# Gated cross attention and mixture of experts: router over all tiles beside eight shared groups, rows gathered by token list

**Profiler page.** The page is one execution under the profiler, slowest core; times in us unless marked ns, Lnnn a source line. Parts: engine busy times, 40 slices in busy tenths (PEclk is TensorE's granted clock), DMA queues, the critical chain, the costliest instruction groups (busy, mean ns, idle before and its releaser), DMA issues.

```text
span 1166.8 us, 31809 instructions
## 1 busy us (share of the span) xinstructions
PE 979.6 (84%) x10399; PEld 821.0 (70%) x10400; DVE 662.4 (57%) x1475; ACT 635.1 (54%) x1505; POOL 317.8 (27%) x440
## 2 busy tenths in 40 slices
PE   3787778787787778712999999999999998999997
PEld 2565555565565556511899899899899897888886
DVE  4788888888888888823432332332332332555455
ACT  2766666666666666601655555555555554544542
POOL 5244444444444444330000000000000002345433
PEclk9989999989999999855999999999999999999999
DMA  4333223223333332115211111111111103334333
GB/s 133 112 115 102 94 94 97 92 87 97 99 99 99 99 96 88 51 45 177 79 42 54 48 42 54 48 41 54 51 39 54 53 27 100 100 100 126 119 106 100
DMA packets 84089, 96.71 MB, mean 83 GB/s; under 512 B 9416, under 2 KB 77648, under 8 KB 84048
## 3 DMA queue, kind: packets, MB, share of 16 engines
q1 hardware_dynamic: 73296, 75.01, 20.6%
q0 software_dynamic: 6144, 16.79, 4.5%
q10 hardware_dynamic: 4608, 4.37, 1.2%
HBM read 60.74 MB, written 35.39 MB: 82 GB/s over the span
## 4 chain that ended last, share of the span: by engine, by line
PE 44%; DMA 4%; DVE 3%; issue 1%; SPq 1%; ACT 1%; ACTq 1%; POOL 0%; DVEq 0%; POOLq 0%
PE ps L83 14%; PE ps L85 14%; PE ps L84 14%; DMA xg<-xnt_dram 2%; PE ps L1125 1%; DMA out<-og 1%; DMA b_sb<-in_b 1%; DVE og L1089 1%; SPq L888 0%; DVE cg L1086 0%; DVE cg L1081 0%; ACTq L930 0%; SPq L873 0%; ACT a L972 0%; ACT a_h L978 0%
## 5 line engine op out<-in xcount | busy, mean ns | idle before, releaser
L949 ACT ACTIVATE a<-ps,b_sb 128x256 f32<-128x256 f32 x312 | 130.5, 472 | 159.3 <-PE ps L85 156.8
L403 ACT ACTIVATE p<-ps,mx 128x128 f32<-128x128 f32 x512 | 144.0, 398 | 121.9 <-DVE mx L484 121.9
L83 PE MATMUL ps<-xbt_h,w_h 128*128 128x256 f16 x624 | 171.0, 274 | 4.6 <-DVE xbt_l L1041 4.6
L84 PE MATMUL ps<-xbt_l,w_h 128*128 128x256 f16 x624 | 171.0, 274 | 0.0
L85 PE MATMUL ps<-xbt_h,w_l 128*128 128x256 f16 x624 | 171.0, 274 | 0.0
L83 PE MATMUL ps<-w_h,a_h 128*128 x624 | 170.1, 273 | 0.1
L84 PE MATMUL ps<-w_l,a_h 128*128 x624 | 170.1, 273 | 0.0
L85 PE MATMUL ps<-w_h,a_l 128*128 x624 | 170.1, 273 | 0.0
L914 POOL COPY ig<-pos_all 128x1 uint32 (+1 forms) x64 | 8.7, 179 | 516.8 <-DMA ydisp<-og 452.6
L1041 DVE TENSOR_TENSOR xbt_l<-ps,xbt_h 128x512 f16<-128x512 f32 x39 | 27.0, 691 | 209.0 <-ACT xbt_h L954 209.0
L1045 DVE TENSOR_TENSOR a_l<-a,a_h 128x2048 f16<-128x2048 f32 x39 | 89.4, 2292 | 83.9 <-ACT a_h L958 83.9
(11 more groups left out here) (195 smaller groups left out, 2765.6 us busy)
## 6 DMA issues: line engine op xcount, KB each, us to landing
stage<-in_w SPq DMA_DIRECT2D x32, 512.0 KB, 3.6
xb<-xdisp SPq DMA_DIRECT2D x39, 256.0 KB, 2.7
ydisp<-og SPq DMA_DIRECT2D x39, 256.0 KB, 2.2
xs<-in_x SPq DMA_DIRECT2D x32, 128.0 KB, 2.1
cs<-in_ctx SPq DMA_DIRECT2D x32, 128.0 KB, 2.1
xr<-in_x SPq DMA_DIRECT2D x32, 128.0 KB, 2.1
x_dram<-x SPq DMA_DIRECT2D x32, 128.0 KB, 3.5
xnt_dram<-xnt SPq DMA_DIRECT2D x32, 128.0 KB, 1.7
```

The costliest lines, as they stand in the source:

```text
L83: eng.matmul(out, stationary[0], moving[0], start=start, stop=False)
L84: eng.matmul(out, stationary[0], moving[1], start=False, stop=False)
L403: ins = act.activation(p[par][:, n, :], ps[:, g, i * P:(i + 1) * P], ACT.Exp, bias=mx[par][:, n:n + 1])
L949: ins = act.activation(a32[:, f * R:(f + 1) * R], h_ps(f), ACT.Silu, scale=1 / WSCALE, bias=b1_sb[:, bass.ds(own_e * FB + f, 1)])
```

**Timings so far.**

- time, median of 3 (lowest to highest): 1167.44 us (1167.31 to 1167.47)
- profiled execution, its own time: 1168.58 us
- span of the profile: 1166.8 us
- TensorE (PE) busy: 979.6 us, 84%
- VectorE (DVE) busy: 662.4 us, 57%
- ScalarE (ACT) busy: 635.1 us, 54%
- GpSimd (POOL) busy: 317.8 us, 27%

**Reference program.**

```python
# x, ctx: (32, 128, 256) f32, so 4,096 tokens in 32 tiles of 128 rows
x = x + tanh(g_xattn) * attention(layernorm(x), ctx, ctx)   # 16 heads of 16
h = layernorm(x).reshape(4096, 256)
probs = softmax(h @ Wg)                       # 8 experts
vals, idx = top_k(probs, 2); weights = vals / (sum(vals) + 1e-9)
y = sum over the 2 experts e of weights * (silu(h @ W1[e] + b1[e]) @ W2[e] + b2[e])   # 256 -> 1024 -> 256
y = y + 0.1 * (silu(h @ Ws1 + bs1) @ Ws2 + bs2)             # shared expert, every token
out = x + tanh(g_ffn) * y
```

**Change tried.**

- The router leaves the attention steps. These keep only the logits (`logits`); the second block chooses the experts of all 32 tiles at once (`choose`, `place`) and writes token numbers to per-expert lists (`tdisp`, 64 indirect writes of 128 words). Normed rows are stored as they are (`xrow`), and each expert step gathers its 256 rows by token list.
- The second block has 55 blocks: 8 shared groups, 39 expert steps, 8 shared groups. The front groups add the shared part to `x2_dram`. Each back block also combines the gathered rows of one front group (two units a block).
- Attention: the lists of all engines are reordered, a tile's transposes and weighted sums move into the step of its scores, the projections two steps ahead; `SPARE_MM` and the rank matmuls go; `p` and `pt` are single and lie in the unused part of the weight buffers. Twenty weight chunks (4 shared, 16 expert) are split in attention, the other 16 beside the front groups.

```diff
-NDUMMY = E
+NFRONT = NG // 2
+NBACK = NG - NFRONT
+NBLK = NG + NSTEP
+SCHUNK = 4
+EARLY = E * KB // 2 * 2
-SPARE_MM = 10
...
 # attention, TensorE, step t
+                b = t
+                if live(b, NB):
+                    pe.wait_ge(qk_ready, b + 1)
+                    wait(pe, pt_ready, GRP * (b - 1) + GRP)
...
...
+                if live(t, NB):
+                    turn(t, 0)
...
+                if live(t, NB):
+                    turn(t, 1)
...
+                if live(t, NB):
+                    attend(t, 0, par)
+                    turn(t, 2)
...
-                    for _ in range(SPARE_MM):
-                        pe.matmul(t0, wa[0][:, WV, 0, 0:P], acts[1 - par][0][:].rearrange("p n k -> p (n k)"),
-                                  start=True, stop=True)
...
 # attention, GpSimd
-                    for k in range(TOPK):
-                        pool.indirect_dma_start(
-                            out=v["xdisp"], out_offset=bass.IndirectOffsetOnAxis(pos[1 - par][:, k:k + 1], 0),
-                            in_=xn2[1 - par][:], in_offset=None).then_inc(scattered[1 - par], 16)
...
 # second block, GpSimd
+            pool.wait_ge(list_ready, 1)
+            for n in range(NB):
+                for k in range(TOPK):
+                    pool.indirect_dma_start(
+                        out=v["tdisp"], out_offset=bass.IndirectOffsetOnAxis(pos_list[:, n, k:k + 1], 0),
+                        in_=token_no[:, n:n + 1], in_offset=None).then_inc(listed[n % 2], 16)
+            pool.wait_ge(null_stored, 16)
             pool.wait_ge(rows_ready, 1)
+            def step(j, par, inner):
+                b = j + 2
+                if is_expert(b):
+                    wait(pool, xbt_mm, b - NFRONT - 1)
+                    wait_apart(pool, spare, tokg_loaded[par], 16 * half(b - NFRONT, par) + 16)
+                    for i in range(GB):
+                        pool.indirect_dma_start(
+                            out=xb[par][:, i, :], out_offset=None, in_=v["xrow"],
+                            in_offset=bass.IndirectOffsetOnAxis(tokg[par][:, i:i + 1], 0)).then_inc(xb_loaded[par], 16)
...
+            for u in range(2 * NBACK):
+                g = u // 2 if u % 2 == 0 else NFRONT + u // 2
+                wait(pool, yg_used, u - 1)
                 for k in range(n):
                     pool.indirect_dma_start(
+                        out=yg[u % 2][:, k, :], out_offset=None, in_=v["ydisp"],
...
 # second block, VectorE: choose() ahead of block 0's low half, place() behind it,
 # pads, step_tables and gates behind blocks 1, 2 and 3
+            def choose():
+                logits = v["logits"][:]
+                then(dve.tensor_reduce(lmax, logits, AX, ALU.max))
...
+            def place():
+                dve.wait_ge(rank_mm, 1)
...
+                dve.tensor_copy(pos_list[:], pick).then_inc(list_ready, 1)
...
 # second block, SyncE, ahead of the first expert step
+                    sp.wait_ge(table_ready, 1)
+                    sp.wait_ge(padded, 16 * (E + 1))
+                    for i in range(2):
+                        sp.wait_ge(listed[i], 16 * TOPK * NB // 2)
+                    tokens(sp, NFRONT, 0)
```

More of the change, by code:

```diff
@@ L66, in half, with steps @@
     return b // 2 if isinstance(b, int) else (b - par) // 2
[L69 to L77, removed]
+def steps(eng, first, loops, last, body):
+    at = first
+    for lo, hi, kind in loops:
+        for t in range(at, lo):
+            body(t, t % 2, None)
+        with eng.Fori(lo, hi - 1, 2) as t:
+            body(t, lo % 2, kind)
+            body(t + 1, (lo + 1) % 2, kind)
+        at = hi
+    for t in range(at, last + 1):
+        body(t, t % 2, None)
 def three(eng, out, stationary, moving, start, stop):
@@ L185, in attention @@
         mx = two("mx", [P, NH])
-        p = two("p", [P, NH, P])
-        bias32, bias_l = (p[i][0:2, 0:4 * D // P, :].rearrange("r h k -> r (h k)") for i in range(2))
+        LATE_AT = EARLY * F
+        late = [tile[:, LATE_AT:] for tile in (*v["w1_hl"], *v["w2_hl"])]
+        PB, TB = NH * P * 4, 4 * P * 2
+        assert PB <= E * KB * F * 2 - LATE_AT and 2 * GRP * TB <= E * KB * F * 2 - LATE_AT
+        p = late[0][:, 0:PB].bitcast(F32).rearrange("p (h k) -> p h k", h=NH)
+        bias32, bias_l = (p[0:2, i * 4 * D // P:(i + 1) * 4 * D // P, :].rearrange("r h k -> r (h k)") for i in range(2))
         bias_h = v["w1_hl"][0][0:2, 0:8 * D].bitcast(F16)
-        pt = [hl(f"pt{i}", [P, 4, P]) for i in range(GRP)]
+        pt = [[late[1][:, (2 * g + i) * TB:(2 * g + i + 1) * TB].bitcast(F16).rearrange("p (n k) -> p n k", n=4)
+               for i in range(2)] for g in range(GRP)]
         rec = buf("rec", [P, NH])
@@ L196, in attention @@
         xnt = two("xnt", [P, 2, KB, P], F16)
[L197 to L217, removed]
+        av_ps = ps[:, 4, 0:NH * VW].rearrange("p (h w) -> p h w", h=NH)
+        turn_ps = qk_ps = ps[:, 5, :].rearrange("p (n k) -> p n k", n=4)
+        v_ps, logit_ps = ps[:, 6, 0:D], ps[:, 6, 0:E]
+        o_ps = ps[:, 7, 0:D]
+        ot_ps = xnt_ps = ps[:, 7, 0:D].rearrange("p (n k) -> p n k", n=KB)
         def four(g):
@@ L262, in _, with step @@
                 sp.dma_start(bias32[:, n * D:(n + 1) * D], v[w].partition_broadcast(2)).then_inc(bias_loaded, 16)
-            def step(t, par):
-                b = t + 2
+            def step(t, par, more):
+                o = 1 - par
+                b = t - 4
                 if live(b, NB):
[L267 to L285, removed]
+                    wait(sp, xnt_ready, b + 1)
+                    sp.dma_start(v["xnt_dram"][bass.ds(b * P, P), :],
+                                 xnt[par][:].rearrange("p i n k -> p (i n k)")).then_inc(xnt_stored[par], 16)
                 b = t - 2
@@ L615, in _ @@
-            steps(dve, FIRST, LO, HI, LAST, step)
+                b = t - 2
+                if live(b, NB):
+                    dve.wait_ge(x2_ready, b + 1)
+                    dve.bn_stats(st2[par][:], x2[par][:]).then_inc(ln2_self, 1)
+                b = t - 4
+                if live(b, NB):
+                    dve.wait_ge(lr_mm, b + 1)
+                    dve.tensor_scalar(v["logits"][:, bass.ds(b, 1), :].rearrange("p n e -> p (n e)"), logit_ps,
+                                      1 / WSCALE, None, ALU.mult).then_inc(lr_ready, 1)
@@ L617, in _ @@
+            steps(dve, FIRST, LOOPS, LAST, step)
         @block.tensor
@@ L636, in parts, with project @@
                 return [tile[(slice(None), *at)] for tile in tiles]
-            def step(t, par):
+            def project(b, par, n, w):
+                for d in range(KB):
+                    cols = slice(d * P, (d + 1) * P)
+                    for k in range(KB):
+                        three(pe, qk_ps[:, n + d, :], parts(wa, w, k, cols), parts(acts[par], n + k), k == 0, False)
+                    ins = pe.matmul(qk_ps[:, n + d, :], bias[:, w, cols], ones[:], start=False, stop=True)
+                return ins
@@ L639, in step @@
+            def step(t, par, more):
+                o = 1 - par
                 b = t
                 if live(b, NB):
-                    pe.wait_ge(acts_ready, b + 1)
-                    wait(pe, on_ready, b - 1)
-                    for n, w in ((0, WQ), (KB, WK)):
-                        for d in range(KB):
-                            cols = slice(d * P, (d + 1) * P)
-                            for k in range(KB):
-                                three(pe, qk_ps[:, n + d, :], parts(wa, w, k, cols), parts(acts[par], n + k), k == 0, False)
-                            ins = pe.matmul(qk_ps[:, n + d, :], bias[:, w, cols], ones[:], start=False, stop=True)
@@ L649, in step @@
-                    ins.then_inc(qk_mm, 1)
+                    pe.wait_ge(qk_ready, b + 1)
+                    wait(pe, pt_ready, GRP * (b - 1) + GRP)
+                    for d in range(KB):
+                        for i, j in ((0, 0), (0, 1), (1, 0)):
+                            for g in range(GRP):
+                                r = slice(32 * g, 32 * g + 32)
+                                ins = pe.matmul(ps[:, g, D * d:D * d + D], q[par][i][r, d, :],
+                                                km[par][j][r, d, :, :].rearrange("p i k -> p (i k)"),
+                                                start=(i == j), stop=(i == 1))
+                                if d == KB - 1 and i == 1:
+                                    ins.then_inc(s_mm, 1)
@@ new lines, in step @@
+                b = t - 2
+                if live(b, NB):
+                    pe.wait_ge(ot_ready, b + 1)
+                    if live(t - 4, NB):
+                        pe.wait_ge(xnt_ready, t - 3)
+                    for k in range(KB):
+                        three(pe, o_ps, parts(ot, k), parts(wa, WO, k), k == 0, False)
+                    pe.matmul(o_ps, ones[:], bias[:, WO, :], start=False, stop=True).then_inc(oproj_mm, 1)
+                b = t - 4
+                if live(b, NB):
```

(142 more changed lines are left out.)

1004 lines of the change are left out of this document (474 added, 530 removed).

**Effect.** New time over old: 1.0189, so slower.

The changed kernel takes 1188.26 us (1186.43 to 1193.91, 4 runs) against 1167.38 us before in the same comparison: a ratio of 1.0189, with a 95% interval of 1.0155 to 1.0224. The change made it slower, by 1.9%. The profiled execution took 1188.14 us, with a span of 1186.3 us.

What follows compares the result with a forecast made beforehand. Attention was taken as bound by its score-bank loop, the experts by TensorE, the end by GpSimd's gathers and the og reload: 440 + 120 + 431 + 100 = 1,091, 1,093 us with the extra lead-in step; range 1,050 to 1,138.

Steps and rivals of the forecast that it cites:

- Attention's loop: In attention: the use of the four score banks turns the loop, estimated at 12.4 us a tile, saving 70 us.
- the term of 440 us: Attention's share of the predicted sum: with the shorter loop, attention ends near 440 us.
- The way to a slower kernel that was named: Attention: without filling matmuls TensorE's clock falls, a tile takes over 17 us, kernel ends near 1,210; chance of slower 0.07.
- the hole: Between attention and experts: TensorE has 4.45 us of work in 500 to 525 us; about 15 us expected to remain.
- 80 us forecast: Before the experts: 64 indirect list writes on GpSimd take about 80 us, starting some 20 us into the block.
- 64 gathers at the end and the reload of the output tile: Last eight shared groups: GpSimd and the og reload pace them at 12.2 us a block; 100 us against 189.
- 39 expert steps stay at 429.5 us: Expert stage: bound by TensorE, so its 39 steps keep their time of 429.5 us.

**Why the prediction was wrong.**

The main cause of the outcome: the 64 indirect writes that build the token lists, 128 words of 4 B each, ran beside the eight shared groups that were moved ahead of the experts, and made the other transfers of that stretch two to three times as slow (a 512 KB weight load landed after 10.3 us instead of 5, a 128 KB tile after 5.8 instead of 2.1). As the groups' stores, reloads and weight loads follow one another on SyncE's list, a group took 23 to 36 us instead of 13 to 14. (One of these groups is long for another reason too: nine small writes that pad the lists stand ahead of its weight loads on SyncE's list, and it took 25 us with the wide list as well.) With list entries of 512 B instead of 4 B, and SyncE's order as it was, the kernel took 1155.0 us instead of 1188.3, though its list writes took 17 us longer (108.6 instead of 91.6). With 64 writes of 512 B a row in the place of the narrow ones and nothing else beside the groups, these took 13.4 us each, but for one of 28 at the small writes that pad the lists.

Point by point, against a forecast of 1,093 us:

- Attention's loop shortens from 14.6 to 12.4 us a tile, and attention ends near 440 us. The mechanism was right and its size nearly so. VectorE's additions to the residual, one a tile, mark the pace; first the kernel before, then the one after (duration min, median, max in ns, first and last start in us):

```profile
L525 DVE SCALAR_TENSOR_TENSOR x<-ps,tgate,xr x27: 469/475/477, 49.8 to 439.6; 128x256 f32<-128x256 f32 x27
```

```profile
L525 DVE SCALAR_TENSOR_TENSOR x<-ps,tgate,xr x31: 471/483/486, 55.5 to 442.7; 128x256 f32<-128x256 f32 x31
```

  These are 14.99 us a tile before and 12.91 after, and the second block starts 71.6 us earlier (70 were forecast for the loop). It starts at 455.9 us, so the term of 440 us was 16 us short: the last tile's addition stands at 448.4 us, and another 7.5 us pass before the second block.
- The way to a slower kernel that was named: without the filling matmuls the clock falls, and a tile takes over 17 us. The kernel is slower, but not in this way. The clock fell, from a mean of 0.95 between the first and the last of these tiles to 0.83, with stretches of 0.79, but not to the lower level throughout, and the tile was still 12.9 us. Where the granted clock was 0.95 again, from 360 to 430 us, and no weights were split, a tile was 11.9 us, against 13.7 from 200 to 280 us, at 0.79 and with a split in every tile; the two are not divided.
- Eight shared groups, about 11 us each, fill the hole, and the experts start some 120 us after attention. This step failed: the stage took 184.3 us. It costed the groups by TensorE's work, and asked of the list writes only how long GpSimd would need for them (80 us forecast, where the prediction's own price of 1.145 us and an issue of 0.23 gives 88, and 91.6 were measured, from 481.6 us), not what they do to the transfers beside them. It did not follow the groups' own chain either: output added, stored, next tile loaded, next weights loaded and split. With 14 of the 16 weight chunks not loaded the kernel took 1149.8 us, and the stage 142 us. There the list held the experts: it started 24 us into the stage, took GpSimd 96 us, and 23 more passed until the first expert's input. So some 42 of the 64 us that were missed belong to the groups, and the rest to the path of the list. With the weight loads issued ahead of the waits the kernel took 1165.9 us. With the list writes moved behind the groups, these took 13 us each, but for one of 29 at the pad writes. The total rose to 1223.5 even so, because the writes then stood alone.
- 64 gathers at the end and the reload of the output tile set the pace: 100 us instead of 189. Right in its mechanism, 109.2 us in its size. GpSimd is held by the gathers for 90 of these us (71.8 busy, 18.3 between them), and VectorE waits for their rows and for the reloaded tile. The waits of the kernel after from 1077 to 1187 us (total us, times, longest):

```profile
POOL yg L955 <- issue: 18.3, 60, 0.3
...
DVE og L1101 <- DMA yg<-ydisp,pos_all: 11.7, 5, 4.2
...
DVE og L1101 <- DMA og<-x_dram: 7.8, 3, 5.0
```

  Eight blocks finish 10.8 to 14.0 us apart, where the forecast had 12.2.
- 39 expert steps stay at 429.5 us (431 in the sum). They took 436.9 from the first input to the last output, where the kernel before took 430.3. From the fourth on the steps are 10.9 us apart in both kernels; 5.0 of the 6.6 us more lie behind the last expert's input, where TensorE now does the first product of one of the last eight shared groups (from 1066.3 us) ahead of the last expert's second one.

The terms missed by 16 (attention), 64 (front), 6 (experts) and 9 us (end): 95 us, and two thirds of it is one step.

What the runs leave open: why narrow writes hold the others up. The queue that carries them shows 2.2% of the engines' time, so it is not seen there. The Trainium skill, "DMA: Bandwidth & Descriptors", Specifications, says that below 512 B the engines do a read-modify-write. The runs agree with a limit of that kind, in that 4 B rows stretched the neighbours and 512 B rows hardly did; no run here tries a width between, or shows the read. The distance between the rows in memory grew with their width, and no run divides the two. The narrow writes seem to land late themselves: where the list held the experts, it took 10.2 and 11.8 us from the last write on GpSimd to the first gather by the list, and 5.2 with the wide list.

**What to carry to other kernels.**

Work that is moved into an idle stretch is priced by its whole chain there, stores and reloads included, and by what its new neighbours do to the DMA, not by the busy time of its main engine. A stream of narrow indirect writes looks free in bytes and in queue share; the landing times of the other transfers beside it are where it is paid, and padding each row can be cheaper than the narrow row. Where many transfers share one issuing list, look for a load that could be issued earlier but stands behind a wait for another tile: that order cost six groups 9 us while landings were short, and 20 when they were not.

**What was not expected of the hardware.**

- 64 indirect writes of 128 rows of 4 B, in 91.6 us, stretched the landing of 128 KB loads from 2.1 to 5.8 us and of 512 KB loads from 4.6 to 10.3, with 0.03 MB moved; list writes with rows of 512 B moved 3.35 MB in the same 86 us and left a 512 KB load at 5.1 us.
- An indirect transfer of 128 rows most often holds GpSimd for 0.94 to 0.99 us and 0.30 us more until the next, whether its rows are of 4 B, 512 B or 1 KB. Some take 1.2 to 3.1 us, so the mean of the narrow ones was 1.13.
- Issuing eight small writes whose address comes from a register took SyncE 7.81 us, where two loads of a fixed address took 0.82 to 0.91.
